# Shared-expert product of a mixture-of-experts layer: GpSimd and ScalarE in place of VectorE in the closing

**Profiler page.** One profiled execution on the slowest core, in us unless ns is written; L12 is line 12 of the kernel. 1 busy time (PEld: TensorE's weight loads), 2 busy tenths in 40 slices (PEclk: granted clock), 3 DMA queues, 4 the chain that ended last, 5 costly groups with the idle time before them and its releaser, 6 DMA issues.

```text
span 469.1 us, 13799 instructions
## 1 busy us (share of the span) xinstructions
PE 417.9 (89%) x4332; PEld 338.6 (72%) x4332; DVE 303.7 (65%) x1071; ACT 282.2 (60%) x708; POOL 247.9 (53%) x283
## 2 busy tenths in 40 slices
PE   1577789999999999978888999999999999987995
PEld 1555567777777777756764899998999999973664
DVE  3764757899989989897985344444444444440987
ACT  4055388788767887757762466676677667751110
POOL 1070000655566666766767756665666666661342
PEclk9979799999999999999999999999999999997999
DMA  8999991122122212238634889677787757744998
GB/s 270 332 352 299 301 298 42 59 70 82 70 70 70 70 70 70 94 108 244 182 104 138 262 256 306 187 240 226 202 247 240 245 161 212 230 137 176 411 384 309
DMA packets 57056, 91.78 MB, mean 196 GB/s; under 512 B 7744, under 2 KB 43714, under 8 KB 56976
## 3 DMA queue, kind: packets, MB, share of 16 engines
q1 hardware_dynamic: 44592, 63.26, 44.9%
q0 software_dynamic: 10080, 25.45, 14.8%
q10 hardware_dynamic: 2304, 2.10, 1.3%
HBM read 84.00 MB, written 40.82 MB: 266 GB/s over the span
## 4 chain that ended last, share of the span: by engine, by line
PE 62%; DVE 15%; ACT 9%; issue 7%; SPq 4%; DMA 2%; ACTq 1%; POOLq 0%; POOL 0%; DVEq 0%
PE ps_low L1279 31%; PE ps L1279 24%; PE ps_low L1336 4%; DVE nmax L822 3%; ACT probt L584 3%; PE ps L1459 2%; ACT kpair L590 2%; SPq L380 1%; SPq L369 1%; SPq L322 1%; ACT qt L597 1%; ACT wring L511 1%; DMA x_sb<-slot_rows 1%; DVE h_all L806 1%; DMA x_sb<-x 1%
## 5 line engine op out<-in xcount | busy, mean ns | idle before, releaser
L486 POOL DMA_INDIRECT y_rows<-x_sb x114 | 112.2, 984 | 63.2 <-issue 49.3
L1279 PE MATMUL ps_low<-probt,vaug 128*128 128x128 f32 x912 | 121.7, 277 | 2.2 <-ACT probt L552 2.2
L1279 PEld LDWEIGHTS ps_low<-probt,vaug 128*128 128x128 f32 x912 | 110.8, 192 | 4.6 <-ACT probt L552 4.0
L545 ACT COPY vaug<-wring 128x512 f32 x115 | 70.9, 616 | 32.1 <-issue 29.0
L1241 DVE TENSOR_TENSOR probt<-probt,ps_low 128x128 f32<-128x128 f32 x100 | 28.8, 288 | 89.4 <-issue 81.9
L1279 PE MATMUL ps<-wring,probt 128*128 x228 | 68.6, 383 | 1.8 <-DVE probt L1021 1.4
L459 POOL DMA_INDIRECT slot_rows<-row,slot_ix x48 | 48.4, 1009 | 16.9 <-issue 16.6
L459 POOL DMA_INDIRECT slot_rows<-xring,slot_ix x48 | 47.2, 983 | 17.7 <-issue 17.4
L425 POOL TENSOR_TENSOR rs<-rv,minus_half 128x2 f32<-128x2 f32 (+1 forms) x20 | 13.1, 657 | 81.2 <-DVE nm L816 81.2
L1009 DVE TENSOR_SCALAR x_sb<-ps,x_sb 128x256 f32<-128x256 f32 x114 | 54.5, 478 | 1.1 <-PE ps L1279 1.0
L822 DVE TENSOR_REDUCE nmax<-ps_low 128x8 f32<-128x1024 f32 x32 | 38.9, 1217 | 17.1 <-PE ps_low L1279 17.1
(11 more groups left out here) (232 smaller groups left out, 735.6 us busy)
## 6 DMA issues: line engine op xcount, KB each, us to landing
wring<-wexp SPq DMA_DIRECT2D x115, 384.0 KB
x_sb<-slot_rows SPq DMA_DIRECT2D x115, 129.0 KB
x_sb<-y_rows SPq DMA_DIRECT2D x16, 768.0 KB, 6.8
slot_rows<-pads SPq DMA_DIRECT2D x1, 8256.0 KB, 34.4
x_sb<-x SPq DMA_DIRECT2D x3, 2048.0 KB, 18.5
slot_rows<-pads SPq DMA_DIRECT2D x5, 516.0 KB, 10.0
x_sb<-x SPq DMA_DIRECT2D x4, 512.0 KB, 5.4
out<-h_all ACTq DMA_DIRECT2D x16, 128.0 KB, 6.5
```

Of the source, the lines that this page charges most:

```text
L486: nc.gpsimd.indirect_dma_start(out=y_dram, out_offset=bass.IndirectOffsetOnAxis(ap=xy[:, q, TO_AT:TO_AT + 1].bitcast(I32), axis=0), in_=xy ...
L545: nc.scalar.copy(wst[:, v % 2, :], wring[:, ds(slots.pop(v), 1), 0:KT * 2 * INTER].rearrange("p a n -> p (a n)")).then_inc(S("wst_ready"), 1)
L1279: return nc.tensor.matmul(*a, **k)
```

**Old kernel.**

| what | value |
|---|---|
| time, median of 3 runs | 468.79 us (468.64 to 469.83) |
| the profiled execution's own time | 471.01 us |
| its span | 469.1 us |
| TensorE matmul busy | 417.9 us (89%) |
| VectorE busy | 303.7 us (65%) |
| ScalarE busy | 282.2 us (60%) |
| GpSimd busy | 247.9 us (53%) |

**Task.**

```python
x = hidden_states.reshape(-1, H)                                   # 2048 x 256
shared = jax.nn.silu(x @ sg_w.T) * (x @ su_w.T) @ sd_w.T           # inner width 256
...
h = jax.nn.silu(jnp.einsum('th,eih->eti', x, eg_w)) * jnp.einsum('th,eih->eti', x, eu_w)
routed = jnp.einsum('eti,ehi,te->th', h, ed_w, comb)
return (shared + routed).reshape(B, S, H)
```

**Change tried.** For groups 1 to 3, VectorE's multiplication of SiLU by `psU` is gone. ScalarE copies each half of `psU` into `late_u`, a view of the SBUF tile `xring`, which the attention phase used. GpSimd multiplies `sth` by `late_u` into `sht`, at the same places among the images (`MUL_AT`). TensorE's up halves of the next group now wait for ScalarE's copy instead of for the multiplication. ScalarE does its copies of a group behind that group's SiLU; its stores of the output come after the last copy.

```diff
+        late_u = xring[:].rearrange("p t n -> p (t n)")[:, 0:2 * 2 * D].rearrange("p (m n) -> p m n", m=2)
...
+            def late_mul(j):
+                for m in range(2):
+                    pool.wait_ge(S("gu_silu"), 2 * j + m + 1)
+                    pool.wait_ge(S("up_copied"), 2 * (j - 1) + m + 1)
+                    wait(pool, S("shared_done"), 4 * (j - 1))
+                    nc.gpsimd.tensor_tensor(sht[:, j % 2, m, :], sth[:, m, :], late_u[:, m, :], ALU.mult).then_inc(
+                        S("sh_chain"), 1)
+
             for b in range(NB):
+                if b in MUL_AT:
+                    late_mul(MUL_AT[b])
                 f = fin_sb[:, b % NFIN, :, :]
                 pool.wait_ge(S("fin_half"), b + 1)
                 nc.gpsimd.tensor_tensor(f[:, 0, :], f[:, 0, :], f[:, 1, :], ALU.add).then_inc(S("fin_two"), 1)
...
             for j in range(1, 4):
                 shared_silu(j)
+                for m in range(2):
+                    act.wait_ge(S("gu_done"), 4 * j + 3 + m)
+                    wait(act, S("sh_chain"), 2 * (j - 1) + m + 1)
+                    nc.scalar.copy(late_u[:, m, :], psU[m][:]).then_inc(S("up_copied"), 1)
...
             for b in range(NB + 2):
-                if b in MUL_AT:
-                    shared_mul(MUL_AT[b])
                 if b < NB:
...
                     if m < 2:
                         pe.wait_ge(S("gu_silu"), 2 * (j - 1) + m + 1)
                     else:
-                        pe.wait_ge(S("sh_chain"), 2 * (j - 1) + m - 1)
+                        pe.wait_ge(S("up_copied"), 2 * (j - 2) + m - 1)
```

More of the change, by code:

```diff
@@ L252, in build @@
                      "x2_transposed", "x2t_ready", "gate_done", "gate_tanh", "g_chain", "score_read", "sel_ready",
-                     "pos_done", "key_read", "d_chain", "pool_step", "gu_done", "gu_silu", "sh_chain", "counted",
+                     "pos_done", "key_read", "d_chain", "pool_step", "gu_done", "gu_silu", "up_copied", "sh_chain", "counted",
                      "shared_done", "h2_ready", "row_ready", "t_chain", "t_count", "t_cum", "t_past", "t_rows",
```

**Outcome.** Slower: a run takes 0.8% more time than it did.

The changed kernel takes 472.34 us (median of 10 runs, 471.23 to 474.22), the kernel before 468.72 us in the same set (10 runs, 466.64 to 471.35). The ratio is 1.008, with a 95% interval of 1.0056 to 1.0104: slower by 3.6 us.

The account below looks back on a forecast made before the run. The prediction took TensorE to bound the closing, through the start of group 3's down products. Losses of 1.0, 0.4 and 0.9 us at groups 1 to 3 summed to 2.3 us, giving 471.0 us, range 469.6 to 472.5.

Parts of the forecast that it names:

- TensorE sets the pace: In the closing, from 438.25 us, the chain of waits was said to run through TensorE's down and up products.
- the start of group 3's down products: Start at about 460.2 us before the change; down products, last sums and last store were said to follow it.
- The multiplication at 1.6 us: GpSimd's multiplication, estimated from its 0.83 us 128x256 additions at double the elements: 1.6 us each, 3.2 us a group.
- Group 1, a loss of 1.0 us: Ahead of group 1's down products: GpSimd's multiplications end at about 439.3 us, where TensorE went on at 438.25.
- Group 2, a loss of 0.4 us: Ahead of group 2's down products: multiplications end at 451.8 us; TensorE, 1.0 us late, would want them at 451.3.
- VectorE would be relieved by 1.3 us a group: VectorE loses its multiplications, 1.3 us a group; little comes back, since its sums wait for TensorE at the end.
- Group 3, a wait of 2.4 us: TensorE ahead of group 3's down products: last up product 460.1 us, copy 460.8, second multiplication 462.5; a 2.4 us wait.
- The loss of 0.9 us: At group 3's down products: the wait of 2.4 us set against 1.54 us before, 0.9 us lost.
- the late stores would drain in time: ScalarE stores only after its last copy, at about 461 us; stores bunch but should drain before the last one.
- a longer pause could cost clock: In the closing, a longer pause that lowers TensorE's clock would add to the loss; no size given.
- The sum of 2.3 us: Total loss at TensorE over the three groups' down products, 2.3 us; slower given a chance of 0.78.

**Why it came out slower, and where the prediction was right and wrong.**

The main cause is the length of the multiplications on GpSimd: 1.60 us each where VectorE took 0.68. Part of that is VectorE holding GpSimd up in turn: of each group's two multiplications the first took 1.26 us, and the second, which came behind a held sum of VectorE, 1.88 to 1.97. The multiplications act in two ways. TensorE, which sets the end of the closing, waits for them ahead of each group's down products: 1.83, 1.39 and 2.68 us, 5.9 in all, where it waited 1.3 us for VectorE before. And while they run they hold up VectorE's sums, so that the addition of GpSimd ahead of group 2's multiplications came 1.1 us late. The kernel became slower by 3.6 us (468.72 to 472.34).

What shows it: with ScalarE's copies and late stores kept but the multiplication given back to VectorE the kernel took 468.6 us, with 2.1 us of waits. With only half the columns multiplied by GpSimd and the other half of the product left out, at the same places and behind the same copies, it took 469.4 us, with 3.1 us of waits. With the multiplications moved one image forward it took 470.6 us, with 3.2 us. And with the kernel before left whole and GpSimd's multiplications added as work whose result nothing reads, it took 471.9 us against 469.0, of which 1.6 us, by its profile, is TensorE at half its clock behind a wait of 3.01 us. What is left, an estimate of 1.3 us, is what the held sums cost there beside the clock.

- That TensorE sets the pace, and that the start of group 3's down products carries the change to the end: right. From the first sum behind those products to the end of the span it took 7.2 us before and after (461.91 to 469.1, 463.32 to 470.5).
- The multiplication at 1.6 us, worked out from GpSimd's 0.83 us additions of half the size: right in number, 1.60, and in part by luck. An addition took 0.72 us while VectorE stood idle, so 0.83 already holds some of VectorE's hold-up, and doubling it doubled that too. The first multiplication of each group took 1.26 us and the second, behind a sum of VectorE, 1.88 to 1.97; about 0.7 us of a group's 3.2 is thus held time, which the prediction does not name. In the Trainium skill, GPSIMD Engine Reference, section 3.1, a two-input addition of 2048 elements takes 1.96 times as long on GpSimd as on VectorE. Here, at 512 elements and with one operand of VectorE in PSUM, the ratio is 1.26 / 0.68 = 1.9 without the hold-up and 1.60 / 0.68 = 2.4 with it.
- Group 1, a loss of 1.0 us: the wait was 1.83, but against the profile that the forecast was read from the loss was right. That profile was of a run 2.3 us above its median, in which TensorE was still at a granted clock of 0.50 (1.2 GHz) from 428 to 430 us, and its first up products took 13.60 us. In the changed kernel they took 12.78, and in the five other profiled runs 12.26 to 12.72, so TensorE stood ready 0.8 us sooner against the row loads that release GpSimd, and 1.83 less 0.82 is 1.0.
- Group 2, a loss of 0.4 us (0.5 by the prediction's own figures, 451.8 less 451.3, which makes its sum 2.4): too small, 1.39. Here the step that failed is that VectorE would be relieved by 1.3 us a group and the additions would stay where they were; what GpSimd does to VectorE's sums was put at nothing. Beside the multiplications of group 1 two sums took 1.50 and 1.48 us instead of 0.96 and 0.42, which is 1.6 us held, and the relief went into a wait of 1.12 us for the third row load. So GpSimd's eighth addition, behind which its multiplication for group 2 stands, came 16.6 us after VectorE's first sum instead of 15.5. Beside the multiplications of group 2 it went the same way (1.95 and 1.48 us instead of 0.95 and 0.41).
- Group 3, a wait of 2.4 us: nearly right, 2.68, with 0.59 us of copy and the second multiplication behind the first. The loss of 0.9 us was too small, 1.3, because the wait before was 1.34 us and not 1.54: the chain leaves TensorE for VectorE at 458.66 us, but the last up product ran to 458.91.
- That the late stores would drain in time: right. They landed in 1.9 us at the median (6.5 before), and the kernel with the same late stores and VectorE's multiplication lost nothing.
- That a longer pause could cost clock: not in the profiled run of the change, where the clock stayed at 1.00 behind 1.39 and 2.68 us of wait. It did so in the two runs in which GpSimd made the multiplications as extra work beside VectorE's own, at 0.50 behind waits of 2.45 and 3.01 us.

The sum of 2.3 us (471.0 us) was right in its sign and too small by 1.3 us; in the profiles the shortfall lies in groups 2 and 3, by 1.0 and 0.4 us of wait. The time lay just inside the range of 469.6 to 472.5.

The hold-up of VectorE follows the kind of operand. Sums with both inputs in SBUF went from 0.41 to 1.48 us beside GpSimd; multiplications with one input in PSUM stayed at 0.68. The Trainium skill, SBUF — State Buffer, section "Who interferes with whom", says that a VectorE instruction with two SBUF inputs contends with a GpSimd instruction that reads SBUF, that the ports the two share are an exclusive lock, so that the order of issue decides which one blocks, and that a VectorE instruction with at most one SBUF input does not contend. The traces agree: 1.07 us lost beside a multiplication of 1.97 us, and none with PSUM.

Left open: how the 3.6 us divide between TensorE's direct wait and the held sums, since a shorter multiplication lowers both.

**What to carry to other kernels.**

Before work goes from VectorE to GpSimd, take its length there from a row, ask whether that row stood beside VectorE's work (0.72 us alone and 0.84 beside it, for one addition here), set it against the slack of the engine that waits for it, and add what it holds up on VectorE: sums from SBUF beside it grew by 0.55 to 1.1 us each. Work that reads PSUM on VectorE is the last to move, for it was the part that did not collide and it saved a copy. Look also whether the profiled run stands on its kernel's median before tenths of a microsecond are read from it.

**What the runs showed of the hardware.**

- VectorE's record of an instruction includes the time for which GpSimd holds it: 0.41 us became 1.48 us, with no idle time shown ahead of it. In the changed kernel this gave VectorE more busy time (306.3 us for 303.7) with less work.
- The hold works both ways: GpSimd's addition of 128x256 took 0.72 us when VectorE stood idle and 0.84 us beside it, and its multiplication of that size took 0.72 us with VectorE idle and 1.29 us beside a sum that had begun before it. In the changed kernel a multiplication of 128x512 took 1.26 us, and 1.88 to 1.97 behind a sum.
- TensorE came back at 1.2 GHz after waits of 2.45 and 3.01 us in two runs, and at 2.4 GHz after one of 2.68 us in another.
